# Start-up and seams of a fused two-layer graph kernel: reading the variance sum before the clips, smaller first loads, other places for turns and spreads

## The diff under test

At the start, the first load of x is split in two and goes out ahead of the four scalar parameters. VectorE reads the variance sum before it clips any x block. ScalarE runs a copy of one column early, so that its table is loaded by then. Weight blocks and x blocks are scaled in another order, the third x block is turned inside the first product, and the fourth behind it. Later, stripe 0's turns 7 to 15 stand one block of `times_q` later in group 0; turns and spreads stand at other steps of groups 1 and 2; the second half of stripe 3 is loaded ahead of x block 8; and VectorE's row maxima of stripe 3 stand between the last parts of stripe 2, ahead of `moments(6)`. The arithmetic is the same.

```diff
--- before.py
+++ after.py
@@ -31,10 +31,9 @@
     J = 4
     NS = NB // J
     H = NB // 2
-    LOADS = [(0, 2), (2, 2), (4, 4), (8, 4), (12, 4)]
+    LOADS = [(0, 1), (1, 1), (2, 2), (4, 4), (8, 4), (12, 4)]
     NZD = NB - J
     NP = NS * H
-    WARM = 45
     WN = F * F
     LEAD = 7
 
@@ -213,10 +212,6 @@
         def _(sp):
             for c in range(FC):
                 sp.dma_start(wr[:, c, :], w_v[:, c, :]).then_inc(ld_w[c], 16)
-            sp.wait_ge(par_zero, 1)
-            for i, a in enumerate((sf, wgt_alpha, act_alpha, act_alpha2)):
-                sp.dma_start(par[0:1, i:i + 1], a.rearrange("(a b) -> a b", a=1)).then_inc(ld_par, 16)
-
             def load_rows(g):
                 b, n = LOADS[g]
                 sp.dma_start(xr[:, b:b + n, :], x_rows[:, b:b + n, :]).then_inc(ld_x[g], 16)
@@ -251,16 +246,21 @@
                 sp.dma_start(sa[:, n % 2, :, :], adj_pair[p, :, :, G * F:(G + 1) * F]).then_inc(ld_sa[n % 2], 16)
 
             load_rows(0)
+            sp.wait_ge(par_zero, 1)
+            for i, a in enumerate((sf, wgt_alpha, act_alpha, act_alpha2)):
+                sp.dma_start(par[0:1, i:i + 1], a.rearrange("(a b) -> a b", a=1)).then_inc(ld_par, 16)
             load_rows(1)
+            load_rows(2)
             for j in range(2):
                 for h in range(2):
                     load_nat(0, j, h)
-            load_rows(2)
+            load_rows(3)
             for j in range(2, J):
                 for h in range(2):
                     load_nat(0, j, h)
-            load_rows(3)
             load_rows(4)
+            load_rows(5)
+
             def load_half(S, h):
                 for j in range(J):
                     load_nat(S, j, h)
@@ -280,8 +280,8 @@
             load_x(6)
             load_x(7)
             load_half(3, 0)
+            load_half(3, 1)
             load_x(8)
-            load_half(3, 1)
             for m in range(9, NZD + 1):
                 load_x(m)
             for k in range(H - 2):
@@ -481,14 +481,15 @@
                                      scale=eu[:, i:i + 1]).then_inc(uh_done, 1)
 
             act.wait_ge(consts, 4)
+            nc.scalar.activation(wst[:, 4:5], nhalf[:, 0:1], ACT.Copy)
             act.wait_ge(w_step, 1)
             for c in range(FC):
                 nc.scalar.activation(wr[:, c, :], wr[:, c, :], ACT.Identity, bias=wst[:, 3:4]).then_inc(w_mean, 1)
+            weight_int(0)
             x_hi(0)
-            weight_int(0)
             weight_int(1)
+            weight_int(2)
             x_hi(1)
-            weight_int(2)
             weight_int(3)
             x_hi(2)
             for b in range(NB):
@@ -600,12 +601,10 @@
                 nc.vector.tensor_scalar(v, v, pinv[:, ALPHA_A:ALPHA_A + 1], 1.0, ALU.mult,
                                         ALU.min).then_inc(x_clip, blocks)
 
-            dve.wait_ge(par_step, 2)
-            clip_x(0, 1)
             dve.wait_ge(w_tot, 2)
             nc.vector.tensor_scalar(wst[:, 5:6], ps[:, TB + 2, 0:1], WN / (WN - 1.0) / P, None, ALU.mult).then_inc(w_step, 1)
-            clip_x(1, 1)
-
+
+            dve.wait_ge(par_step, 2)
 
             nc.vector.tensor_scalar(c1[:, :], parb[:, ALPHA_A:ALPHA_A + 1], 1.0 / BITS_A,
                                     parb[:, ALPHA_W:ALPHA_W + 1], ALU.mult, ALU.mult).then_inc(par_step, 1)
@@ -743,17 +742,19 @@
                                                in1=deg[:, :], op0=ALU.mult, op1=ALU.add).then_inc(dg_step, 1)
 
             scale_w(0)
+            clip_x(0, 1)
+            level_w(0)
             scale_w(1)
-            level_w(0)
+            scale_w(2)
             level_w(1)
-            scale_w(2)
+            level_w(2)
+            clip_x(1, 1)
+            scale_w(3)
+            level_w(3)
             x_lo(0)
-            scale_w(3)
-            level_w(2)
-            level_w(3)
             clip_x(2, 1)
+            clip_x(3, 1)
             x_lo(1)
-            clip_x(3, 1)
             x_lo(2)
             clip_x(4, 2)
             for b in range(NB):
@@ -805,12 +806,16 @@
             scales(2)
             at_low(2, 0, 1, 2, 3, 4)
             moments(5)
-            at_low(2, 5, 6, 7, 8, 9, 10, 11, 12, 13, 14, 15)
+            at_low(2, 5, 6, 7, 8, 9, 10, 11)
             row_max(3, 0, 0)
+            at_low(2, 12)
             row_max(3, 1, 0)
+            at_low(2, 13)
+            row_max(3, 2, 0)
+            at_low(2, 14)
+            row_max(3, 3, 0)
+            at_low(2, 15)
             moments(6)
-            row_max(3, 2, 0)
-            row_max(3, 3, 0)
 
             moments(7)
             for j in range(J):
@@ -902,7 +907,7 @@
                 for _ in range(n):
                     nc.tensor.transpose(ps[:, TB, 0:P], ident[:, :], ident[:, :])
 
-            keep_warm(WARM // 2)
+            keep_warm(22)
 
             pe.wait_ge(ones_done, 1)
             pe.wait_ge(w_mom, 1)
@@ -911,7 +916,7 @@
             nc.tensor.matmul(ps[:, TB + 1, 0:4], ones, par[:, :], start=True, stop=True).then_inc(par_all, 1)
             pe.wait_ge(w_step, 3)
             nc.tensor.matmul(ps[:, TB + 2, 0:1], ones, wst[:, 2:3], start=True, stop=True).then_inc(w_tot, 1)
-            keep_warm(WARM // 3)
+            keep_warm(15)
 
             def spread(S):
 
@@ -938,8 +943,11 @@
                 for c in range(FC):
                     if b == 0:
                         pe.wait_ge(wi_done, c + 1)
-                    if c == FC // 2 and b + 3 < NB:
-                        turn_x(b + 3)
+                    if c == FC // 2:
+                        if b == 0:
+                            turn_x(2)
+                        elif b + 3 < NB:
+                            turn_x(b + 3)
                     for t in range(2):
                         mm = nc.tensor.matmul(ps[:, b % 2, :], xit[:, b % 4, t, c * P:(c + 1) * P],
                                               wi[:, c, :], start=(c + t == 0), stop=(c == FC - 1 and t == 1))
@@ -963,12 +971,13 @@
                     mm.then_inc(tb_ready, 1)
 
             turn_x(0)
-            keep_warm(WARM // 10)
+            keep_warm(5)
             turn_x(1)
-            keep_warm(WARM // 5)
-            turn_x(2)
+            keep_warm(8)
             for b in range(NB):
                 times_w(b)
+                if b == 0:
+                    turn_x(3)
                 if b == 9:
                     turn(0, 0, 1)
                 if b == 11:
@@ -993,8 +1002,8 @@
 
             pe.wait_ge(s1_free, NB)
             for k in range(NZD):
-                if k < 5:
-                    turn(0, *range(7 + 2 * k, min(9 + 2 * k, NB)))
+                if 0 < k < 6:
+                    turn(0, *range(5 + 2 * k, min(7 + 2 * k, NB)))
                 if k == 8:
                     turn(1, 0, 1)
                 if k == 9:
@@ -1036,8 +1045,8 @@
             def places(steps):
                 return {divmod(s, NB): k for k, s in enumerate(steps)}
 
-            group(1, places([26, 30, 37, 40, 42, 44, 46, 47, 49, 51, 53, 54, 56, 58, 60, 62]))
-            group(2, places([14, 17, 21, 26, 28, 31, 33, 36, 38, 41, 43, 46, 48, 51, 53, 56]))
+            group(1, places([22, 26, 31, 34, 36, 39, 41, 43, 45, 47, 50, 52, 54, 56, 59, 61]))
+            group(2, places([16, 20, 24, 29, 31, 34, 36, 38, 41, 43, 45, 48, 50, 52, 55, 57]))
             group(3, {})
 
             def times_z(n):
```

## The computation

```python
# x (2048, 512), adj (2048, 2048), weight (512, 512), all f32; alpha values are scalars
def _L0_gnn_ref(x, adj, sf, weight, wgt_alpha, act_alpha, act_alpha2):   # 4-bit quantised layer
    w_norm = (weight - mean(weight)) / std(weight, ddof=1)
    weight_q = _weight_quant(w_norm, wgt_alpha, 3)
    x = _act_quant(x, act_alpha, 4)
    support = relu(matmul(x / act_delta, weight_q / wgt_delta) * act_delta * wgt_delta)
    support_q = _act_quant(support, act_alpha2, 4)
    return matmul(adj / sf, support_q / support_delta) * sf * support_delta

def _L1_gnn_ref(x, adj, A):                                             # called with A = adj
    a = (A + A.T) * 0.5 + eye
    dinv = sum(a, axis=1) ** -0.5
    return (adj @ (dinv[:, None] * a * dinv[None, :])) @ x

x = layernorm(x + _L0_gnn_ref(x, adj, ...))
x = layernorm(x + _L1_gnn_ref(x, adj, adj))
```

## The kernel as it stood

| what | before |
|---|---|
| time, median of 3 runs | 542.76 us (541.15 to 542.82) |
| profiled execution | 543.56 us, span 541.7 us |
| TensorE busy | 524.1 us, 97% of the span |
| VectorE busy | 313.8 us, 58% |
| ScalarE busy | 195.1 us, 36% |
| GpSimd busy | 95.3 us, 18% |
| TensorE in the chain that ended last | 92% |
| first slices, granted clock in tenths | 8899999999979... |

### Profiler output for the unedited kernel

The page is one execution under the profiler, slowest core; times in us unless marked ns, Lnnn a source line. Parts: engine busy times, 40 slices in busy tenths (PEclk is TensorE's granted clock), DMA queues, the critical chain, the costliest instruction groups (busy, mean ns, idle before and its releaser), DMA issues.

```text
span 541.7 us, 6700 instructions
## 1 busy us (share of the span) xinstructions
PE 524.1 (97%) x2608; PEld 276.7 (51%) x2608; DVE 313.8 (58%) x468; ACT 195.1 (36%) x360; POOL 95.3 (18%) x185
## 2 busy tenths in 40 slices
PE   7899999999799999999999999999999999999996
PEld 6687656556356444444444444444444444444455
DVE  5698687967966865789978978852022121121121
ACT  3596776787675233322333333411011010001000
POOL 2354100554332735100000000000011010010001
PEclk8899999999979999999999999999999999999999
DMA  8900452967621752333233233213013112112111
GB/s 277 398 25 1 152 197 81 337 224 247 234 104 59 277 189 96 100 117 116 89 106 117 80 115 108 88 39 117 0 41 116 40 39 77 40 39 70 47 40 39
DMA packets 27079, 63.34 MB, mean 117 GB/s; under 512 B 2600, under 2 KB 2600, under 8 KB 26920
## 3 DMA queue, kind: packets, MB, share of 16 engines
q1 hardware_dynamic: 24808, 55.58, 30.5%
q0 software_dynamic: 2240, 7.34, 3.6%
HBM read 50.33 MB, written 11.53 MB: 114 GB/s over the span
## 4 chain that ended last, share of the span: by engine, by line
PE 92%; DVE 3%; DMA 2%; SPq 1%; issue 1%; ACT 1%; POOL 0%; POOLq 0%; DVEq 0%
PE ps L1085 31%; PE ps L1062 31%; PE ps L989 19%; PE ps L944 6%; PE ps L961 5%; DMA nat<-in_adj_dram 1%; PE ps L930 1%; DMA at_hi<-in_x_dram 1%; DVE rmax L644 1%; DVE at_lo L634 0%; ACT at_hi L430 0%; SPq L215 0%; DVE at_lo L676 0%; PE ps L921 0%; DVE at_lo L639 0%
## 5 line engine op out<-in xcount | busy, mean ns | idle before, releaser
L1062 PE MATMUL ps<-nat,bb 128*128 128x512 f16 x768 | 165.9, 379 | 0.0
L1062 PEld LDWEIGHTS ps<-nat,bb 128*128 128x128 f16 x768 | 75.1, 98 | 90.6
L696 DVE SCALAR_TENSOR_TENSOR lnb<-ps,c,lnb 128x512 f32<-128x512 f32 x31 | 23.2, 747 | 130.2 <-PE ps L1085 130.2
L989 PE MATMUL ps<-q_u,at_hi 128*128 128x512 f16 x256 | 98.3, 384 | 0.0
L989 PE MATMUL ps<-q_u,at_lo 128*128 128x512 f16 x256 | 98.3, 384 | 0.0
L442 ACT ACTIVATE x1t<-lnb,rv 128x512 f32<-128x512 f32 x31 | 25.2, 813 | 180.4 <-POOL rv L362 180.4
L474 ACT ACTIVATE bb<-sa,dk 128x512 f16<-128x512 f32 x64 | 44.0, 716 | 102.4 <-DVE sa L712 60.4
L1085 PE MATMUL ps<-q_u,at_hi 128*128 128x512 f16 (+1 forms) x272 | 76.7, 366 | 0.0
L1085 PE MATMUL ps<-nat,at_hi 128*128 128x512 f16 (+1 forms) x272 | 76.7, 366 | 0.0
L728 DVE SCALAR_TENSOR_TENSOR bb<-sa,dk,bb 128x512 f16<-128x512 f32 x64 | 47.2, 764 | 30.6 <-ACT bb L474 30.5
L676 DVE SCALAR_TENSOR_TENSOR at_lo<-ps,s_a,at_hi 128x512 f16<-128x512 f32 x64 | 45.3, 748 | 17.9 <-ACT at_hi L430 17.8
(11 more groups left out here) (104 smaller groups left out, 469.3 us busy)
## 6 DMA issues: line engine op xcount, KB each, us to landing
nat<-in_adj_dram SPq DMA_DIRECT2D x32, 512.0 KB, 7.3
sa<-in_adj_dram SPq DMA_DIRECT2D x32, 512.0 KB, 3.6
lnb<-in_x_dram SPq DMA_DIRECT2D x16, 256.0 KB, 3.2
x_scratch<-x1t POOLq DMA_DIRECT2D x16, 256.0 KB, 2.8
lnb<-x_scratch SPq DMA_DIRECT2D x16, 256.0 KB, 2.7
out_dram<-x1t SPq DMA_DIRECT2D x16, 256.0 KB, 2.0
at_hi<-in_x_dram SPq DMA_DIRECT2D x3, 1024.0 KB, 15.3
z_scratch<-bb POOLq DMA_DIRECT2D x12, 256.0 KB, 3.5
```

The lines of the kernel that those rows point to most:

```text
L989: mm = nc.tensor.matmul(ps[:, m % J, :], a[:, k, m * P:(m + 1) * P], q_sb[:, k, :], start=(k == 0 and a is at_hi), stop=(k == NB - 1 and a ...
L1062: mm = nc.tensor.matmul(ps[:, u_bank(i), :], bb[:, n % 2, a, kk, j * P:(j + 1) * P], z[:, k, t, :], start=(k == 0 and a + t == 0), stop=(k ...
```

## Expected

The prediction took TensorE, busy 97% of the span, to bound the kernel. It summed 6.8 (wait at spread 3 and slow clock) + 1.5 (start) - 0.5 (group 0) = 7.8 us off, 534.9 us, 8 in 10 between 532.3 and 538.3.

## Timing with the edit

Run time went down by 0.63%.

The changed kernel takes 539.69 us (median of 14 runs, 538.22 to 541.65) against 542.92 us (541.15 to 545.65) beside it: a ratio of 0.9937, interval 0.9922 to 0.9953, so by the ratio 3.4 us less (2.6 to 4.2), where 7.8 us were forecast. The two medians stand 3.2 us apart, the two profiled executions further: 538.33 us with a span of 536.5 against 543.56 with 541.7, a difference of 5.2 us. Where the other 2.0 us come from is part of what the experiments had to find.

What follows compares the result with a forecast made beforehand.

Steps and rivals of the forecast that it cites:

- the wait that it was made for: Ahead of the spread of stripe 3: TensorE's stand of 4.30 us would vanish; 6.8 us together with the slow clock.
- the load: Second half of stripe 3, issued at 139.38 behind x block 8 and `moments(6)`: would go out some 5 us earlier.
- The slow clock: Behind the wait at spread 3: ten matmuls at 0.43 us against about 0.22; with spread and turn some 2.5 us more.
- The start: Start of the kernel: first product, at 17.68, could start about 2 us earlier; counted as 1.5 us off.
- the turn of x block 4: At the start: first turn of x blocks 4 to 7 began at 22.56, at best near 21.1 after the change.
- Group 0: 0.80 us wait ahead of turn 7 goes, about 1.3 us wait ahead of spread 1 comes: net loss 0.5 us.
- Group 1: Spread 2 moves 2.6 us earlier against a slack of 3.7 us, and holds; no term in the sum.
- The forecast direction, faster: Whole kernel: chance 0.93 of being faster, 0.04 within 0.3%, 0.03 slower.

## Looking back

### Why the direction was right and the size wrong

The change was forecast to take 7.8 us off; it took off 3.4. It removed the wait that it was made for, a stand of 4.30 us by TensorE ahead of the spread of stripe 3, but ScalarE, on whose first `at_hi` of that stripe TensorE depends seven steps later (at turn 4, turns counted from 0), was hardly earlier than before.

In this part times are also counted from the first turn of stripe 0, since the start differs between executions. "Spread 3" is the spread of stripe 3, the last. Read from the traces, in us:

| kernel | first turn of stripe 0 at | spread 3, after it | first at_hi of stripe 3, after it | turn 4 of stripe 3, after it | first product of layer 2, after it |
|---|---|---|---|---|---|
| before | 42.26 | 107.7 | 110.0 | 114.1 | 162.5 |
| later part alone | 40.00 | 104.9 | 109.8 | 111.4 | 160.0 |
| the whole change | 40.28 | 107.0 | 110.5 | 112.1 | 159.2 |
| the whole change, group 1 as before | 39.91 | 105.6 | 110.4 | 112.0 | 160.9 |

**The main cause: behind the wait, ScalarE was as late.** The prediction took the 4.30 us for which TensorE stood ahead of spread 3, and 2.5 us of slow clock behind them, as wholly given back: 6.8 us. The wait did vanish. The step that failed is the worth of the 4.30 us, of which about 0.8 came back. Turn 4 of the stripe needs the first `at_lo`, and that needs the first `at_hi` on ScalarE, which in the trace before had ended its last row sum only 0.8 us ahead of the moment when the scale came. So the `at_hi` stayed within 109.8 to 110.5 us, though the spread moved by up to 2.8. Before, turn 4 could have begun at about 111.5 us (the first `at_lo` began at 153.06 and takes 0.75, so 153.8, less 42.26) and began at 114.1 because of the slow clock; after the change it begins at 112.1, or 2.0 us earlier. Since it now stands three steps later in its group (3 x 0.43 = 1.3 us), TensorE has done so much more by then: 3.3 us in all, of which 2.5 are the slow clock (114.1 less 111.5) and the remaining 0.8 are all that is left of the wait. The first product of layer 2 came 3.2 us earlier (162.46 and 159.22), and the medians stand 3.2 apart. With the later part of the change alone (the loads, the row maxima and the steps of stripe 3), the kernel took 538.9 us against 541.8, by the ratio again 3.3 us (2.2 to 4.4), with a new wait of 2.49 us at turn 4. That ScalarE held turn 4 is shown by a run in which two layer-norm outputs stood behind the first three `at_hi` instead of ahead of them: the waits at turn 4 went, though longer ones came a few turns on and the kernel took 546.9 us.

**What made the wait vanish: more than the load.** The prediction named the load first: it stood behind another load that waited for `moments(6)`. By the traces this was the smaller part. Before, VectorE stood about 1.2 us for the second half of stripe 3 (0.78 us ahead of the second row maximum, and 0.4 within the next three, which took 3.79 us where four take 4.57 without a wait). Two row maxima of the first half, 2.31 us between `moments(6)` and `moments(7)`, weighed more. With the later part alone the input of spread 3 was ready at 104.9 us instead of 107.6, which is 2.7 us of the 4.30; the three later steps are 1.3, and 0.27 stayed as a wait. No run tried these edits apart.

**The slow clock: about right, but not sure to go.** The prediction counted some 2.5 us for the slow clock behind the wait, and that is the larger part of what was gained. In the trace of the later part alone the clock fell to the 1.2 GHz level behind the 2.49 us wait too; in both traces of the whole change it stayed at 1.00 behind waits of 2.17 and 1.17 us.

**The start: 1.5 us forecast, nothing clear of noise measured.** This is the second term that was too large. The first product did begin earlier than the 17.7 us of before (15.9 us with the start part alone, 16.0 with the whole change). But with the start part alone the kernel took 542.91 us against 543.06, a ratio of 0.9995 (0.9977 to 1.0013), that is 0.3 us, and at most 1.2. The old start reached the first turn of stripe 0 at 40.00 us in one execution and at 42.26 in another; the new one at 39.8 to 42.7 in six. The latest of each, 42.26 and 42.73, had a slow clock in the first products. The prediction compared with one execution that had such a spell (0.59 granted from 19.4 to 22.7 us). It took the turn of x block 4 as the bound, 22.56 us before and 21.1 at best after; the new start reached it at 20.52 us, but the old one, at the full clock, at 20.24. The start is also why the two profiles stand 5.2 us apart and the medians 3.2: 42.26 less 40.28 is 2.0. The Trainium skill, page "TensorE: Matmul & The Clock Gate", section "What's actually happening", says that one and the same kernel has a different number of slow matmuls from run to run; the two traces of the whole change agree, with four matmuls of the first product at 1.18 and at 2.05 us.

**Group 0: the waits were right, their price isn't seen.** The later turns were forecast to save a wait of 0.8 us and to cost 1.3 us ahead of spread 1, 0.5 us in all. The first wait went, and the second was 1.23 us in one trace of the changed kernel and 1.2 in another. But the later part alone, without this one, had the same ratio to before (0.9939 and 0.9937), so the 0.5 us don't show in the time; they weren't measured by themselves.

**Group 1: missed.** The prediction checked the earlier spread 2 against the moment when its input was ready, and that held. It didn't check turn 4 of the same stripe, which was pulled forward with it, against ScalarE: the first `at_hi` began at 116.66 us, behind layer-norm output 3 and two row sums, and TensorE stood 2.17 us. Yet this isn't where the gain went: with group 1 put back the ratio was 0.9952, against 0.9937 with it (no difference clear of noise), since the wait then stood at the next stripe, 2.48 us long.

**What holds ScalarE.** In the changed kernel it waited 2.69 us for GpSimd ahead of output 7, and outputs 1 to 3 followed each other in steps of 5.24 us (102.47, 107.71, 112.96): output on ScalarE, low part and two stores on GpSimd, statistics, next output. Putting two of the outputs behind the first three `at_hi` took the waits of turn 4 away and made others of 4.1 and 3.5 us a few turns on, 546.9 us in all. Working the statistics out ahead of the low part and the stores gave no gain either (ratio 0.9950); there ScalarE waited 1.90 us for a store that gives an output buffer back, but the edit itself had put stores behind statistics that came late, so it is no clean test of the loop. So the outputs are shown to stand close ahead of the first `at_hi`; which link of the loop would have to give first, more buffers or fewer row sums, wasn't tried and stays open.

The forecast direction, faster, was right, and 539.7 us lies above the range of 532.3 to 538.3.

### What to carry to other kernels

When a wait is to be taken away, look up for each engine behind it when it would have been free, and count as gain only the time up to the first of them that is late: here ScalarE was free only 0.8 us before the input it waited for, and of the 4.30 us wait about 0.8 us came back, and the 2.5 us of slow clock behind it. When steps are pulled forward, check each wait that moves with them, not just the first. And where the first microseconds differ by 2 us between executions of one kernel, a start-up change is judged by medians or by two traces at the same granted clock, not by a pair of profiles.

### What the runs showed of the hardware

The same kernel's start took 2.45 us more in one execution than in another (first turn of stripe 0 at 42.73 and 40.28 us), with a granted clock of 0.63 against 0.99 from 12 to 20 us. A wait of 2.49 us was followed by five matmuls of 0.56 to 0.63 us, at a granted clock of 0.50, while behind one of 2.17 us they kept 0.38 us; so two waits of nearly the same length can differ in cost by the spell behind them. GpSimd's power of one column, mostly 0.56 us, took 1.41 to 1.64 us once in each of four of the eight traces, always as the second layer began. In these four TensorE then waited 0.46 to 0.87 us for operands that VectorE makes for that layer, and in the other four not at all; whether the one causes the other wasn't tried.
